# Second attention: scores by key, with rel_k's exponential computed the other way round and multiplied in

**Profile.** The page is one execution under the profiler, slowest core; times in us unless marked ns, Lnnn a source line. Parts: engine busy times, 40 slices in busy tenths (PEclk is TensorE's granted clock), DMA queues, the critical chain, the costliest instruction groups (busy, mean ns, idle before and its releaser), DMA issues. The chain is left out here.

```text
span 2023.3 us, 74766 instructions
## 1 busy us (share of the span) xinstructions
PE 1655.4 (82%) x31490; PEld 1273.6 (63%) x31554; DVE 1288.9 (64%) x2723; ACT 1035.0 (51%) x1891; POOL 759.0 (38%) x613
## 2 busy tenths in 40 slices
PE   1699988888763416999999999999999999957997
PEld 1466666666532305887778777787777877743553
DVE  7666666666597737775757657576575765345555
ACT  1354555555444414665556555565555655524444
POOL 0255555555474313322414124141241412106953
PEclk9899999999976657999999999999999999967998
DMA  3000000000000591011010110101101010040001
GB/s 99 1 2 1 0 0 0 0 0 0 0 1 19 170 283 38 20 25 29 21 28 19 25 29 21 28 19 25 29 21 28 20 24 9 4 132 1 2 1 42
DMA packets 118438, 61.42 MB, mean 30 GB/s; under 512 B 53505, under 2 KB 115457, under 8 KB 118177
## 3 DMA queue, kind: packets, MB, share of 16 engines
q1 hardware_dynamic: 116944, 55.02, 9.8%
q0 software_dynamic: 672, 2.10, 0.3%
q10 hardware_dynamic: 560, 0.26, 0.1%
HBM read 31.80 MB, written 25.43 MB: 28 GB/s over the span
## 5 line engine op out<-in xcount | busy, mean ns | idle before, releaser
L1415 DVE TENSOR_TENSOR S1L<-A,S1H 128x512 f16<-128x512 f32 x512 | 348.9, 688 | 326.7 <-ACT S1H L1395 326.6
L1395 ACT CAST S1H<-A 128x512 f16<-128x512 f32 x512 | 299.0, 585 | 242.1 <-PE A L1313 229.4
L1403 ACT ACTIVATE PF<-B 128x512 f32<-128x512 f32 x512 | 305.9, 597 | 203.4 <-PE B L1343 198.1
L1247 POOL TENSOR_TENSOR qd<-S,gm 128x1024 f16<-128x1024 f16 x64 | 127.4, 2010 | 531.2 <-DMA S<-mT 381.2
L1343 PE MATMUL B<-idh,S1L 128*128 128x64 f16 x4096 | 316.1, 195 | 0.0
L1343 PE MATMUL B<-idh,S1H 128*128 128x64 f16 x4096 | 315.1, 195 | 0.0
L1343 PEld LDWEIGHTS B<-idh,S1L 128*128 128x128 f16 x4096 | 266.1, 99 | 11.4
L1307 PE MATMUL A<-kbd,qst 128*128 128x128 f16 x2048 | 208.6, 226 | 72.6 <-POOL VS L1230 47.6
L1343 PEld LDWEIGHTS B<-idh,S1H 128*128 128x128 f16 x4096 | 267.6, 99 | 0.0
L1338 PE MATMUL B<-qd,toep_bwd 128*128 128x32 f16 x6656 | 232.9, 177 | 35.0 <-POOL qd L1247 35.0
L1307 PEld LDWEIGHTS A<-kbd,qst 128*128 128x128 f16 x2048 | 122.1, 99 | 174.7 <-issue 152.4
(11 more groups left out here) (275 smaller groups left out, 3722.1 us busy)
## 6 DMA issues: line engine op xcount, KB each, us to landing
q_stack<-hs SPq DMA_DIRECT2D x16, 256.0 KB, 3.5
q_groups<-hx SPq DMA_DIRECT2D x16, 256.0 KB, 3.3
k_stack<-hs SPq DMA_DIRECT2D x16, 256.0 KB, 3.3
k_groups<-hx SPq DMA_DIRECT2D x16, 256.0 KB, 3.3
S<-k_groups SPq DMA_DIRECT2D x32, 128.0 KB, 2.6
qst<-q_stack SPq DMA_DIRECT2D x16, 256.0 KB, 3.0
kbd<-k_stack SPq DMA_DIRECT2D x64, 64.0 KB, 2.1
S<-q_groups SPq DMA_DIRECT2D x32, 124.0 KB
```

The costliest lines, as they stand in the source:

```text
L1247: nc.gpsimd.tensor_tensor(*spread(qd[:, t % 2, h], qc[:, h, t * P // JG:(t + 1) * P // JG]), ALU.mult)\
L1395: nc.scalar.copy(S1H[:, t % 2, :, i * KC:(i + 1) * KC], A[i % NA][:, :].rearrange("p (h c) -> p h c", h=H1)).then_inc(s1_hi, 1)
L1403: nc.scalar.activation(PF[:, r % 2, g, :, half * QC:(half + 1) * QC], vb3(B[j % NB]), ACT.Exp, scale=SM1).then_inc(p_ready, 1)
L1415: nc.vector.tensor_tensor(S1L[:, t % 2, :, o], A[i % NA][:, :].rearrange("p (h c) -> p h c", h=H1), S1H[:, t % 2, :, o], ALU.subtract).the ...
```

**Timings so far.**

| | us |
|---|---|
| median of 3 executions | 2017.31 (2016.68 to 2022.1) |
| the profiled execution | 2024.94 |
| its span in the trace | 2023.3 |
| TensorE busy, weight loads beside it | 1655.4 (82%), 1273.6 |
| VectorE busy | 1288.9 (64%) |
| ScalarE busy | 1035.0 (51%) |
| GpSimd busy | 759.0 (38%) |
| mean granted TensorE clock | 0.918 of full |

**Task.**

```python
q = heads(hidden_states @ Wq + bq)      # k, v alike; H = 16, D = 8
scores = jnp.einsum('bhqd,bhkd->bhqk', q, k)
dist_idx = pos_l - pos_r + M - 1        # M = 128; indices out of range are clamped
pos_emb = dist_emb[dist_idx]
rel_q = jnp.einsum('bhld,lrd->bhlr', q, pos_emb)
rel_k = jnp.einsum('bhrd,lrd->bhlr', k, pos_emb)
scores = (scores + rel_q + rel_k) / jnp.sqrt(D)
probs = jax.nn.softmax(scores, axis=-1)
ctx = jnp.einsum('bhqk,bhkd->bhqd', probs, v)
```

**Patch.** S1H and S1L, their passage through the identity and the running maximum are removed. The work now goes by tiles of 128 keys (a unit: one batch and one key tile, 32 in all, again of 16 slots). A slot's main bank holds q.k + rel_q for 128 keys by 32 queries and 16 heads, keys as rows from the start.

rel_k comes out of another pair of matmuls, with the 8 keys x 16 heads of one group as the 128 rows and the queries as columns. ScalarE writes its exponential in f32 to one of four buffers ER, and one DMA per group carries it to R, where each of 8 partitions receives 16 heads by 256, 384 or 512 queries. For queries far behind the keys (distances clamped) nothing of rel_k is left to add, and the main exponential goes to R directly; elsewhere GpSimd and VectorE in turn multiply the main exponential into R. R is the operand of the values' matmuls.

The row maximum for the shift now comes from separate matmuls of q.k alone, one bank of 512 keys per head and query tile, each reduced by VectorE; a constant guard bounds rel_k. X, XH and XL are stored to DRAM before the attention and loaded after it; their SBUF holds qd, V and ER meanwhile. The loops over the batches are written out in full.

```diff
...
+        x_d = scratch("x_keep", (TOK, DIM), F32)
+        xh_d = scratch("xh_keep", (P, TOK), F16)
+        xl_d = scratch("xl_keep", (P, TOK), F16)
...
+                sp.dma_start(x_d.rearrange("(t p) n -> p t n", p=P), X[:, :, :]).then_inc(x_out, 16)
...
+                sp.wait_ge(xl_ok, NCK)
+                sp.dma_start(xh_d, XH[:, :]).then_inc(x_out, 16)
+                sp.dma_start(xl_d, XL[:, :]).then_inc(x_out, 16)
+                sp.wait_ge(x_out, 48)
...
+                        if k == 1:
+                            nc.vector.tensor_reduce(km[:, c:c + 1], qf[:, 1, :], AX.X, ALU.max,
+                                                    apply_absolute_value=True).then_inc(km_ok, 1)
...
+                dve.wait_ge(km_ok, NCK)
+                step(nc.vector.tensor_reduce(km[:, NCK:NCK + 1], km[:, 0:NCK], AX.X, ALU.max))
+                nc.vector.tensor_copy(kw[:, :], km[:, NCK:NCK + 1].to_broadcast([P, P])).then_inc(km_ok, 1)
+                dve.wait_ge(kg_ok, 1)
+                step(nc.vector.tensor_reduce(guard[:, :], RP[:, 0:H1], AX.X, ALU.max))
+                nc.vector.tensor_scalar(guard[:, :], guard[:, :], -SM1, None, ALU.mult)
...
+                pe.wait_ge(km_ok, NCK + 1)
+                pe.wait_ge(rb_ok, NCK)
+                nc.tensor.matmul(RP[:, 0:H1], kw[:, :], bound[:, :], start=True, stop=True).then_inc(kg_ok, 1)
...
+    NR, NER, NE = 3, 4, 4
+    HALF = SEQ // 2
+    KEYS = 21
+    WIN = 2
+    PV0 = 11
+    TURN = 11
+    HEAD0, HEAD = -40, 6
+    FIRST, LAST = -70, ALL + 24
+    PER = LT * SLOTS
+    NEAR = [min((rho + 2) * (P // LC), SLOTS) for rho in range(LT)]
+    BEFORE = [sum(NEAR[0:rho]) for rho in range(LT + 1)]
+    SPREAD_Q = ((53, True), (57, False), (61, True), (68, False))
     with ExitStack() as st:
         qst = sb("qst", [P, QG, SEQ], F16, st)
...
+        kst = sb("kst", [P, 2, QG, SEQ], F16, st)
+        kd = sb("kd", [P, SEQ, H1], F16, st)
+        R = [sb(f"R{i}", [P, H1, SEQ], F32, st) for i in range(NR)]
+        E = [sb(f"E{i}", [P, H1, LC], F32, st) for i in range(NE)]
...
+        qd = X[:, :, :].rearrange("p t c -> p (t c)").bitcast(F16).rearrange("p (h l) -> p h l", h=H1)
+        VS = XH[:, :].bitcast(F32).rearrange("p (t h e) -> p t h e", t=LT, h=H1)
+        er = XL[:, :].bitcast(F32)
+        ER = [er[:, i * SEQ:(i + 1) * SEQ] for i in range(NER)]
...
-                    for h in range(HG):
-                        for part in (S1H, S1L):
-                            mm = nc.tensor.matmul(v[:, h, :], part[:, t % 2, g * HG + h, r * P:(r + 1) * P],
-                                                  idh[:, half * QC:(half + 1) * QC], start=False,
-                                                  stop=(h == HG - 1 and part is S1L), skip_group_check=True)
...
-                def low(b, t, i):
-                    dve.wait_ge(s1_hi, slots(b, t) + i + 1)
-                    o = slice(i * KC, (i + 1) * KC)
-                    nc.vector.tensor_tensor(S1L[:, t % 2, :, o], A[i % NA][:, :].rearrange("p (h c) -> p h c", h=H1),
-                                            S1H[:, t % 2, :, o], ALU.subtract).then_inc(s1_lo, 1)
...
+        def spread_k(eng, b, rho, c):
+            a = slice(rho * 32 + c * 8, rho * 32 + c * 8 + 8)
+            r = slice(rho * P + c * LC, rho * P + (c + 1) * LC)
+            shape = [P, 8, JG, H1]
+            return eng.tensor_tensor(kd[:, r, :].rearrange("p (a j) h -> p a j h", j=JG),
+                                     kc[:, :, a].rearrange("p h a -> p a h").unsqueeze(2).to_broadcast(shape),
+                                     gm[:, :].unsqueeze(1).unsqueeze(3).to_broadcast(shape), ALU.mult)
...
+        def window(eng, u, i):
+
+            n, l = near_no(u, i), i * LC
+            r = R[u % NR][:, :, l:l + LC]
+            return eng.tensor_tensor(r, r, E[n % NE][:, :, :], ALU.mult)
...
+                def rows(u, g):
+                    n = u * SLOTS + g
+                    sp.wait_ge(er_ready, n + 1)
+                    if g == 0:
+                        wait_for(sp, pv_done, (u - NR + 1) * 2 * NHG)
+                    sp.dma_start(R[u % NR][KG * g:KG * (g + 1), :, 0:width(u)],
+                                 ER[g % NER][:, 0:width(u)]).then_inc(r_in[u % NR][g % NER], 16)
...
+                def keys(u, g):
+                    n = u * SLOTS + g
+                    if g % 4 == 0:
+                        pe.wait_ge(kd_ok, u * 4 + g // 4 + 1)
+                    wait_for(pe, er_ready, n - 1)
+                    for k in range(2):
+                        r = u % LT * P + g * KG + k * JG
+                        y = TOFF - r
+                        mm = nc.tensor.matmul(KP[n % 2][64 * k:64 * k + 64, 0:width(u)], kd[:, r:r + JG, :],
+                                              fwd[:, y:y + width(u)], start=True, stop=True, tile_position=(0, 64 * k))
+                    mm.then_inc(kp_ready, 1)
...
+                def scores(u, i):
+                    b, rho, t, l0 = u // LT, u % LT, i // 4, i * LC
+                    if rho == 0 and i % 8 == 0:
+                        pe.wait_ge(bd_in[i // 8], (b + 1) * 64)
+                    if rho == 0 and i % 4 == 0:
+                        mine = SPREAD_Q[t][1]
+                        pe.wait_ge(qdp_ok if mine else qdv_ok, b * 8 + (t // 2) * 4 + 4)
+                    n = u * SLOTS + i
+                    wait_for(pe, e_ready, n - 1)
+                    v = B[n % 2][:, :].rearrange("p (h c) -> p h c", h=H1)
                     for q in range(QG):
...
+                        nc.tensor.matmul(v[:, 4 * q:4 * q + 4, :], kst[:, b % 2, q, rho * P:(rho + 1) * P],
+                                         qbd[:, q, :, l0:l0 + LC], start=(q == 0), stop=False, skip_group_check=True)
+                    if far(u, i):
+                        mm = nc.tensor.matmul(B[n % 2][:, :], bwd[:, 0:P], qd[:, :, l0:l0 + LC], start=False, stop=True,
+                                              skip_group_check=True)
                     else:
...
+                        for a in range(LC // JG):
+                            l = l0 + a * JG
+                            y = rho * P - l + TOFF
+                            mm = nc.tensor.matmul(v[:, :, a * JG:(a + 1) * JG], bwd[:, y:y + P], qd[:, :, l:l + JG],
+                                                  start=False, stop=(a == LC // JG - 1), skip_group_check=True)
                     mm.then_inc(b_ready, 1)
...
+                    for j in range(4):
+                        h = g * HG + 2 * j + p
+                        mm = nc.tensor.matmul(O[g][32 * j:32 * j + 32, l], VS[:, rho, h, :], R[u % NR][:, h, l],
+                                              start=(rho == 0 and half == 0 and p == 0), stop=(rho == LT - 1 and p == 1),
                                               skip_group_check=True, tile_position=(0, 32 * j))
...
+                def head(b, t, h, n):
+                    if t == 0 and h == 0:
+                        pe.wait_ge(qst_in, (b + 1) * 16)
+                        pe.wait_ge(kst_in, (b + 1) * 16)
+                    freed(pe, n - 2)
+                    q, f = h // 4, h % 4
+                    rows = slice(32 * f, 32 * f + 32)
+                    nc.tensor.matmul(MX[n % 2][:, :], qst[rows, q, t * P:(t + 1) * P], kst[rows, b % 2, q, :],
+                                     start=True, stop=True, tile_position=(32 * f, 0)).then_inc(mx_ready, 1)
...
+                def rel(u, g):
+                    n = u * SLOTS + g
+                    act.wait_ge(kp_ready, n + 1)
+                    if n >= NER:
+                        v, k = divmod(n - NER, SLOTS)
+                        act.wait_ge(r_in[v % NR][k % NER], (v // NR * (SLOTS // NER) + k // NER + 1) * 16)
+                    nc.scalar.activation(ER[g % NER][:, 0:width(u)], KP[n % 2][:, 0:width(u)], ACT.Exp, scale=SM1,
+                                         bias=guard[:, 0:1]).then_inc(er_ready, 1)
+
+                def main(u, i):
+                    n = u * SLOTS + i
+                    bank = B[n % 2][:, :].rearrange("p (h c) -> p h c", h=H1)
+                    act.wait_ge(b_ready, n + 1)
+                    if far(u, i):
+                        wait_for(act, pv_done, (u - NR + 1) * 2 * NHG)
+                        nc.scalar.activation(R[u % NR][:, :, i * LC:(i + 1) * LC], bank, ACT.Exp, scale=SM1,
+                                             bias=guard[:, 0:1]).then_inc(e_ready, 1)
+                    else:
+                        k = near_no(u, i)
+                        if k >= NE:
+                            if by_pool(k - NE):
+                                act.wait_ge(mp_ok, (k - NE) // 2 + 1)
+                            else:
+                                act.wait_ge(md_ok, (k - NE + 1) // 2)
+                        nc.scalar.activation(E[k % NE][:, :, :], bank, ACT.Exp, scale=SM1).then_inc(e_ready, 1)
+
...
```

(307 more changed lines are left out.)

248 lines of the change are left out of this document (57 added, 191 removed).

**Forecast.** TensorE was taken to bound the kernel before where the change acts, at 1.9 us a slot. The forecast summed 1,046 + 40 + 512 x 2.3 = 2,264 us, stated as 2,260 us, range 1,850 to 2,730.

**After the run.** Slower: a run takes 27.2% more time than it did.

The kernel takes 2571.62 us (median of 4, 2563.58 to 2629.47) against 2018.11 us before: a ratio of 1.2725, 95% interval 1.2686 to 1.2765, so it is slower by about 553 us. One of the four executions, that of 2629.47 us, was in a slower state and is left out of the ratio; without it the median is 2569.19 us. The profiled execution's span is 2561.8 us, at a mean granted TensorE clock of 0.724.

What follows compares the result with a forecast made beforehand.

Steps and rivals of the forecast that it cites:

- Slower, and by the transfer: Whole kernel: slower, chance 0.59, through one added SBUF to SBUF transfer per slot, 208 KB on average, from only four buffers.
- The rest of the kernel: Outside the 512 slots: about 1,046 us stays as before, apart from some 40 us added for first maxima.
- the first maxima: Before any score: the first batch's 64 maxima, about 0.6 us each, add some 40 us.
- 2.3 us a slot by partial overlap: Slot loop: transfers from four buffers overlap partly, between 1.5 us (full) and 3.2 us (none) a slot.
- The rate of one transfer alone: Transfer to eight partitions: 65 GB/s, so 3.2 us for 208 KB, 5.3 us with the fixed 2.1.
- Were the transfers free of each other, 1,850 us: Slot loop, strongest other way: writes to neighbouring partition groups overlap fully, TensorE sets 1.5 us a slot; no chance of its own.
- the forecast's TensorE time: TensorE per slot: 16 small matmuls removed, a rel_k pair and one maximum added, some 1.3 to 1.5 us.

**Why the prediction was right in kind and wrong in size.**

The main cause of the loss is that each transfer of rel_k's exponentials, one for each of the 512 slots and 208 KB on average, writes to eight neighbouring partitions. With those eight partitions moved four apart, and bytes, buffers and issues kept (the factors then reach other keys, so the run prices the transfer only), the kernel took 2006.49 us instead of 2571.62 us: 565 us, more than the whole loss of 553 us.

**Slower, and by the transfer: right.** The forecast was 2,260 us with 0.59 for slower, because the four source buffers would wait for their transfers. ScalarE's rel_k exponential waited 839.8 us for them.

**The rest of the kernel: right.** The sum took 1,046 us outside the slots and 40 us for the first maxima, 1,086 us together. Measured in one execution, its span of 2561.8 us less the 1481.4 us of the slots is 1,080 us. The first transfer was issued at 801.0 us, 30 us after the first key matmul of the kernel before (771.1), though a maximum took VectorE 0.69 us and not the 0.6 that the forecast used without a row.

**2.3 us a slot by partial overlap: too small; this is the term that failed.** A slot took 2.89 us, and 512 times 0.59 is 302 of the 308 us by which the sum of 2,264 us fell short. Two parts are in it. The rate of one transfer alone was taken as 65 GB/s, from a load of 128 KB to 32 partitions that landed 0.5 us after a transfer of 1 KB to one partition; with a single buffer, so that each transfer goes alone, the second half of 256 KB came at 56 GB/s, so 208 KB need 3.8 us instead of 3.2. The overlap was taken about half way between full (1.5 us a slot) and none (3.2), with no row that showed it. Measured, four buffers bring a slot from 3.8 us, the time that the data alone would need one after another, to only 2.89. Half way between 1.5 and 3.8 would have been 2.65 us: the rate makes up some 0.35 of the missing 0.59 us, the overlap the other 0.24. With two buffers instead of four a slot takes 3.84 us, and with four buffers but neighbours in the queue that write 32 partitions apart 3.54 us. What limits the overlap, and whether more than four buffers would help, was not tried.

By the Trainium skill, SBUF — State Buffer, Door 1: The DMA port swizzle, eight neighbouring partitions reach two ports of about 27 GB/s, and partitions 32 apart share theirs; the trace agrees, with 56 GB/s for the one and 3.54 against 2.89 us a slot for the other. Eight partitions four apart would by the same rule of the Trainium skill reach eight ports; the runs show 94 GB/s there, 1.7 times the rate side by side and not four times.

**Were the transfers free of each other, 1,850 us: wrong.** This was the way in which the kernel might have come out faster, at the 1.5 us a slot that TensorE needs (its work was put at 1.3 to 1.5 us, at its quick matmul times). With the partitions four apart a slot took 1.84 us, and with one row to each of 128 partitions the kernel took 2010.25 us: the new order of the work gains only 0.9% even when its transfers are quick (2006.49 against 2022.65 us). What holds it there was read from the trace and not tried. This is the window view of the run with the partitions four apart: busy time of each engine, granted clock, DMA share and GB/s.

```profile
1000.00:1600.00 600.00, 548.65 (x5738) 276.35 (x5734) 424.42 (x574) 362.87 (x637) 362.63 (x293) 0.85 0.49 141
```

TensorE is busy for 91% of that stretch at a granted clock of 0.85. An estimate from that, 1.84 x 0.91 x 0.85, is 1.43 us of a slot at full clock: by it the forecast's TensorE time was right, and the clock and the waits between the engines, which it left out, bring it to 1.84. In the kernel before, the clock was 0.96 in the same stretch, in the changed kernel 0.61. How much of the changed kernel's 2.89 us would go with a full clock was not separated; but most of ScalarE's wait there, 839.8 of 939.6 us, ended with a transfer and not with a matmul.

**What to carry to other kernels.**

Price an SBUF to SBUF transfer by the partitions that it writes, not by its bytes: 208 KB to eight neighbouring partitions need 3.8 us here behind the fixed time, more than twice the 1.4 us of a slot's TensorE work, and the same bytes to partitions four apart, or to all 128, hardly showed on the path (2006.49 and 2010.25 us in all). When several such transfers are in flight, check where neighbours in the queue write, and do not count on full overlap. And when work leaves TensorE, do not forecast its time at the clock that it has while it is the limit: here 0.96 became 0.61 in the change, and 0.85 with the partitions four apart.

**What was unexpected of the hardware.**

- Four transfers in flight to four different groups of eight partitions brought only 74 GB/s in all, where one alone reaches 56 behind its fixed time.
- Eight partitions four apart, one transfer at a time, gave 94 GB/s between 128 and 256 KB, less than twice the rate side by side; what limits that was not tried.
- Slow transfers hold up others, on their own queue and on another: the load of V, 256 KB to 128 partitions, landed in 17.3 us, and in 3.0 us when the transfers were spread over all partitions; a store of 256 KB on GpSimd's queue took 10.9 and 3.2 us.
